# Two attention layers of a four-layer kernel: lead-in with partial loads and keys first, and banded queries without padding

### What is the reference?

```python
# _L1_attn_ref: 16 heads of 8
qkv = jnp.einsum('bsd,ed->bse', x, w_qkv)
q, k, v = jnp.split(qkv, 3, axis=-1)
...
q, k = _apply_rope(q, ...), _apply_rope(k, ...)
scores = jnp.einsum('bhqd,bhkd->bhqk', q, k) / sqrt(8)
attn = jax.nn.softmax(scores, axis=-1)
out = jnp.einsum('bhqk,bhkd->bhqd', attn, v)
```

```python
# _L1_ffn_ref, one of its two layers
q = l2norm(q) * qs;  k = l2norm(k) * ksc
q, k = rotary_xpos(q, k)
# local_attention: each window of queries sees its own and the previous window of keys
sim = jnp.einsum('bhwid,bhwjd->bhwij', bq, bk)
sim = jnp.where((i < j) | (i > j + WINDOW) | (j == -1), -max, sim)
attn = jax.nn.softmax(sim, axis=-1)
out = jnp.einsum('bhwij,bhwjd->bhwid', attn, bv)
x = x + o @ wo
```

### What was edited?

It does five things.

1. Layer 0's projection is no longer computed inside the normalization of the feed-forward behind it; it gets a block of its own (`project`), and the feed-forward becomes a step of its own.
2. `split_into_bf16` works on the four chunks of keys first, then on those of the queries. The third piece is computed on GpSimd and no longer on VectorE. As soon as the keys are stored, the first quarter of group 0's keys (heads j = 0) is loaded, and as soon as the first chunk of queries is stored, the first quarter of group 0's queries.
3. `grouped_attention` loads the rest of group 0 in quarters, and groups 1 and 2 only after the maxima of blocks 0 and 1 are laid out. The first tops wait for their own quarters.
4. The constants of group 0's buffers are set by GpSimd during the normalization ahead of the split.
5. In the banded layers the queries lie unpadded, [P, 4, T]. Their last operation writes 128 rows at once, and two of three clears are gone. A score matmul takes 64 rows (the rows of its head), and the order is such that even heads (rows 0 to 63, first bank) and odd heads (rows 64 to 127, second bank) alternate. Each matmul that ends a score signals, 16 signals a tile.

```diff
-        layer0_ffn(k, A, lambda c: [(w[:, 3, :], part(y, c))], lambda dve, c, ps: add_to_x(k, c, vec[:, 4:5])(dve, ps))
+        project(k, [("vector", [(w[:, 3, :], part(y, c))], P, CH, add_to_x(k, c, vec[:, 4:5])) for c in range(NC)])
...
 def layernorm(...)
+            @block.gpsimd
+            def _(pool):
+                for tile, value in fills:
+                    pool.memset(tile, value).then_inc(filled, 1)
...
+                if fills:
+                    sp.wait_ge(filled, len(fills))
...
 def split_into_bf16(...)
-    units = [(m, c) for m in range(2) for c in range(NC)]
+    units = [(m, c) for m in (1, 0) for c in range(NC)]
...
-                clear_group(pool, qs, ks, 0, cleared, 0)
+                for n, (m, c) in enumerate(units):
+                    pool.wait_ge(middle_done, n + 1)
+                    pool.tensor_tensor(pieces[:, m, 2, CH * c:CH * (c + 1)], rest[:, n % 2, :],
+                                       pieces[:, m, 1, CH * c:CH * (c + 1)], ALU.subtract).then_inc(low_done, 1)
...
+                    if n == NC + 1:
+                        sp.wait_ge(keys_stored, 16 * NC)
+                        for a, b in PIECE_PAIRS:
+                            r = 24 * a + 8 * b
+                            sp.dma_start(ks[r:r + 8, 0, 0, :], key_rows(pieces_dram, b, 0)[:, 0, :]).then_inc(first_keys[0], 16)
+                    if n == NC + 2:
+                        sp.wait_ge(query_stored, 16)
+                        for a, b in PIECE_PAIRS:
+                            r = 24 * a + 8 * b
+                            sp.dma_start(qs[r:r + 8, 0, 0, :, :], query_rows(pieces_dram, a, 0)[:, 0, :, :]).then_inc(first_queries, 16)
...
 def grouped_attention(...)
-                for g in range(BUFS):
-                    if g:
-                        sp.wait_ge(zeros_set, 2 * g)
-                    load_group(g)
+                for j in range(1, 4):
+                    for a, b in PIECE_PAIRS:
+                        r = 24 * a + 8 * b
+                        sp.dma_start(ks[r:r + 8, 0, j, :], key_rows(pieces_dram, b, 0)[:, j, :]).then_inc(first_keys[j], 16)
+                for c in range(1, NC):
+                    for a, b in PIECE_PAIRS:
+                        r = 24 * a + 8 * b
+                        sp.dma_start(qs[r:r + 8, 0, c, :, :], query_rows(pieces_dram, a, 0)[:, c, :, :]).then_inc(loaded[0], 16)
                 for b in range(blocks):
...
                     sp.wait_ge(laid_out, 48 * (b + 1))
+                    if b + 1 < BUFS:
+
+                        sp.wait_ge(zeros_set, 2 * (b + 1))
+                        load_group(b + 1)
...
                         if m == 0:
-                            pe.wait_ge(loaded[0], 16 * 18)
                             pe.wait_ge(v_copied, 4)
                             pe.wait_ge(ones_set, 1)
+                            pe.wait_ge(first_queries, 16 * 9)
+                        if m % (4 * NC) == 0:
+                            pe.wait_ge(first_keys[m // (4 * NC)], 16 * 9)
...
 def window_qk(...)
-                pool.memset(q_pad[64:P, :, 0, :], 0.0).then_inc(cleared, 1)
+                pool.memset(keys[:, :, 0:64], 0.0).then_inc(cleared, 1)
                 pool.wait_ge(cleared, 1)
-                pool.memset(q_pad[0:64, :, 1, :], 0.0).then_inc(cleared, 1)
-                pool.wait_ge(cleared, 2)
-                pool.memset(keys[:, :, 0:64], 0.0).then_inc(cleared, 1)
-                pool.wait_ge(cleared, 3)
...
-                        for rows, place in places:
-
-                            dve.scalar_tensor_tensor(out=place, in0=inv[rows, u % 2, :], scalar=1e12, in1=both[rows, u % 2, :],
-                                                     op0=ALU.min, op1=ALU.mult).then_inc(rotated, 1)
+                        place = queries[:, m, CH * c:CH * (c + 1)] if m < 4 else keys[:, m - 4, 64 + CH * c:64 + CH * (c + 1)]
+                        dve.scalar_tensor_tensor(out=place, in0=inv[:, u % 2, :], scalar=1e12, in1=both[:, u % 2, :],
+                                                 op0=ALU.min, op1=ALU.mult).then_inc(rotated, 1)
...
 def window_attention(...)
-                            for i in range(4):
-                                h = 4 * half + i
...
-                                pe.matmul(scores(t)[0:64, h, 0:64], q_first, own[:, 0:64], start=False, stop=False)
-                                pe.matmul(scores(t)[0:64, h, 64:P], q_first, before, start=False, stop=(i == 3))
-                                mm = pe.matmul(scores(t)[64:P, h, :], q_second, own, start=False, stop=(i == 3))
-                        mm.then_inc(scored, 1)
+                        for m in range(4):
+                            for r in range(2):
+                                for i in range(2):
+
+                                    rows, place = slice(64 * i, 64 * i + 64), 4 * i + m
+                                    q_half = queries[rows, m, P * t + 64 * r:P * t + 64 * r + 64]
+                                    own = keys[rows, m, 64 + P * t:64 + P * (t + 1)]
+                                    if r == 0:
+                                        pe.matmul(scores(t)[0:64, place, 0:64], q_half, own[:, 0:64], start=False, stop=False)
+                                        pe.matmul(scores(t)[0:64, place, 64:P], q_half, keys[rows, m, P * t:P * t + 64],
+                                                  start=False, stop=(m == 3)).then_inc(scored, 1)
+                                    else:
+                                        pe.matmul(scores(t)[64:P, place, :], q_half, own, start=False, stop=(m == 3))\
+                                            .then_inc(scored, 1)
...
-                        dve.wait_ge(scored, t + 1)
+                        dve.wait_ge(scored, 16 * (t + 1))
```

More of the change, by code:

```diff
@@ L173, in layernorm @@
 def layernorm(k, src, dst, eps, gain=None, bias=None, loads=(), late=(), late_landed=None, again=None, product=None, leave=None,
-              shift=None):
+              shift=None, fills=()):
     nc = k.nc
     spare = (k.s1, k.s2, k.s3, k.s4)
-    names = ("landed product_done left low_shifted high_shifted " + " ".join(n + "_0" for n in Norm.NAMES.split()) + " "
+    names = ("filled landed product_done left low_shifted high_shifted " + " ".join(n + "_0" for n in Norm.NAMES.split()) + " "
              + " ".join(n + "_1" for n in Norm.NAMES.split()))
-    with phase(nc, names, []) as (landed, product_done, left, low_shifted, high_shifted, *sems):
+    with phase(nc, names, []) as (filled, landed, product_done, left, low_shifted, high_shifted, *sems):
         if again:
@@ L612, in clear_group, with query_rows, key_rows, split_into_bf16 @@
     pool.wait_ge(cleared, before + 2)
-def split_into_bf16(k, qk_w, rope, temps, pieces, pieces_dram, qs, ks):
+def query_rows(pieces_dram, a, g):
+    return pieces_dram[0, a, 32 * g:32 * g + 32, :].rearrange("(j d) (c t) -> d c j t", d=8, t=CH)
+def key_rows(pieces_dram, b, g):
+    return pieces_dram[1, b, 32 * g:32 * g + 32, :].rearrange("(j d) t -> d j t", d=8)
+PIECE_PAIRS = [(a, b) for a in range(3) for b in range(3)]
+def split_into_bf16(k, qk_w, rope, temps, pieces, pieces_dram, qs, ks, first_keys, first_queries):
     nc = k.nc
-    units = [(m, c) for m in range(2) for c in range(NC)]
-    names = "straight_done turned_done by_cos by_sin rotated high_done rest_done middle_done low_done cleared stored"
+    units = [(m, c) for m in (1, 0) for c in range(NC)]
+    names = "straight_done turned_done by_cos by_sin rotated high_done rest_done middle_done low_done keys_stored query_stored stored"
     cos_part, sin_part, value, rest = (temps[:, 2 * n:2 * n + 2, :] for n in range(4))
     with phase(nc, names, []) as (straight_done, turned_done, by_cos, by_sin, rotated, high_done, rest_done, middle_done,
-                                     low_done, cleared, stored):
+                                     low_done, keys_stored, query_stored, stored):
         with nc.Block() as block:
@@ L636, in _ @@
                     there = pieces_dram[m, :, :, CH * c:CH * (c + 1)].rearrange("a p t -> p a t")
-                    sp.dma_start(there, pieces[:, m, :, CH * c:CH * (c + 1)]).then_inc(stored, 16)
-                sp.wait_ge(stored, 16 * len(units))
+                    sp.dma_start(there, pieces[:, m, :, CH * c:CH * (c + 1)])\
+                        .then_inc(keys_stored if m else query_stored if c == 0 else stored, 16)
+                sp.wait_ge(stored, 16 * (NC - 1))
             @block.tensor
@@ L650, in _ @@
             def _(dve):
-                for n in range(len(units) + 2):
+                for n in range(len(units) + 1):
                     if n < len(units):
@@ L672, in _ @@
                                           ALU.subtract).then_inc(rest_done, 1)
[L673 to L678, removed]
             @block.scalar
@@ L735, in softmax_schedule, with grouped_attention @@
     return order
```

(61 more changed lines are left out.)

8 lines of the change are left out of this document (4 added, 4 removed).

### What does the profiler show before the change?

How to read it: one execution, slowest core, us unless ns; L and a number is a source line. 1 busy time by engine, 2 the same in 40 slices (tenths; PEclk the granted TensorE clock), 3 DMA queues, 4 the chain that set the end, 5 groups by cost and what they waited for, 6 DMA issues and landing times. The chain is left out here.

```text
span 3375.8 us, 43633 instructions
## 1 busy us (share of the span) xinstructions
PE 2927.7 (87%) x15334; PEld 1346.2 (40%) x15334; DVE 2063.5 (61%) x3754; ACT 1739.2 (52%) x3498; POOL 367.0 (11%) x307
## 2 busy tenths in 40 slices
PE   6546999999997898988865699999999999969999
PEld 3211223322222373364322445545455454434444
DVE  4455999999953863964453376676666765733222
ACT  4304666666673563554432365575665755732222
POOL 0220000000002520520000201011010010004000
PEclk8757999999998998998887799999999999989999
DMA  0251020000001001100012211011010110034000
GB/s 21 74 58 20 1 26 4 1 1 1 1 1 46 26 2 42 34 2 7 10 61 62 51 26 38 1 39 30 10 38 9 30 38 1 1 101 75 0 0 13
DMA packets 70460, 84.68 MB, mean 25 GB/s; under 512 B 13242, under 2 KB 55652, under 8 KB 69732
## 3 DMA queue, kind: packets, MB, share of 16 engines
q1 hardware_dynamic: 64932, 74.56, 10.4%
q10 hardware_dynamic: 5312, 7.34, 0.7%
HBM read 52.23 MB, written 4.26 MB: 17 GB/s over the span
## 5 line engine op out<-in xcount | busy, mean ns | idle before, releaser
L897 ACT ACTIVATE probs_t<-psum 128x1024 f32<-128x1024 f32 x512 | 497.9, 1021 | 337.4 <-PE psum L878 337.2
L921 DVE TENSOR_REDUCE tops<-psum 128x1 f32<-128x512 f32 x960 | 606.8, 684 | 92.9 <-PE psum L851 89.3
L1845 ACT ACTIVATE probs<-psum,neg_max,unscale_l3a 128x512 f32<-128x512 f32 (+3 forms) x640 | 452.2, 713 | 114.1 <-DVE neg_max L1891 112.3
L1882 DVE TENSOR_REDUCE tops<-psum 128x1 f32<-128x512 f32 (+2 forms) x576 | 351.3, 619 | 164.7 <-PE psum L1736 161.7
L1763 PE MATMUL psum<-mats,probs 128*128 128x128 f32 x2176 | 335.1, 278 | 14.1 <-ACT probs L1845 4.9
L851 PE MATMUL psum<-ks_l1a,qs_l1a 96*128 96x512 bf16 x960 | 334.3, 388 | 3.7 <-DVE tops L921 3.7
L878 PE MATMUL psum<-qs_l1a,ks_l1a 99*128 99x512 bf16 x1024 | 305.0, 380 | 32.6 <-DMA qs_l1a<-max_pieces 31.8
L1763 PEld LDWEIGHTS psum<-mats,probs 128*128 128x128 f32 x2176 | 253.4, 141 | 178.0 <-issue 61.3
L1711 PE MATMUL psum<-probs_t,scratch 128*64 128x512 f32 (+3 forms) x1280 | 313.3, 555 | 4.9 <-ACT probs_t L1859 3.9
L867 PE MATMUL psum<-probs_t,scratch 128*32 128x512 f32 x2048 | 272.7, 605 | 0.6 <-ACT probs_t L897 0.6
L1732 PE MATMUL psum<-scratch,q_parts 128*128 128x512 f16 (+3 forms) x640 | 225.3, 352 | 52.2 <-ACT probs L1845 35.7
(11 more groups left out here) (348 smaller groups left out, 4475.4 us busy)
## 6 DMA issues: line engine op xcount, KB each, us to landing
xpos<-in_const_xpos SPq DMA_DIRECT2D x8, 1024.0 KB, 6.7
q_parts<-halves SPq DMA_DIRECT2D x128, 64.0 KB
scratch<-halves SPq DMA_DIRECT2D x128, 64.0 KB
k_low<-halves SPq DMA_DIRECT2D x128, 64.0 KB
xe_l3f<-combine_dram SPq DMA_DIRECT2D x4, 2048.0 KB, 14.6
qs_l1a<-pieces_dram SPq DMA_DIRECT2D x36, 128.0 KB
ks_l1a<-pieces_dram SPq DMA_DIRECT2D x36, 128.0 KB
w_l2f<-in_L_ffn_w ACTq DMA_DIRECT2D x2, 2048.0 KB, 11.2
```

What stands on the lines that cost most here:

```text
L897: act.activation(probs_t[:, n % 4, :], k.psum[:, 2 * CH * (n % 2):2 * CH * (n % 2) + 2 * CH], ACT.Exp, scale=8.0 ** -0.5).then_inc(exped, 1)
L921: dve.tensor_reduce(tops[:, b % 2, m // NC, m % NC:m % NC + 1], ring_bank(e), AX.X, ALU.max)\
L1845: act.activation(probs[:, b % 2, n % 4, CH * j:CH * j + w], k.bank(c % S_BANKS, w), ACT.Exp, scale=unscale[:, h:h + 1], bias=neg_max[:, n ...
L1882: dve.tensor_reduce(tops[:, n % 2, j:j + 1], bank, AX.X, ALU.max).then_inc(part_max, 1)
```

### How fast was the old version?

| | before |
|---|---|
| median of 3 runs | 3374.54 us (3373.56 to 3378.91) |
| the profiled execution | 3377.6 us, span 3375.8 us |
| TensorE busy with matmuls | 2927.7 us, 87% |
| VectorE busy | 2063.5 us, 61% |
| ScalarE busy | 1739.2 us, 52% |
| GpSimd busy | 367.0 us, 11% |
| DMA | 84.68 MB in 70460 packets |
| mean granted TensorE clock | 0.935 |

### What was predicted before the run?

It took the first attention's load-bound lead-in and the banded projection stages to hold what could be won. Terms -62 - 46 + 4 = -104 us gave 3270 us, range 3248 to 3300.

### Did it help?

Run time went down by 3.5%.

The kernel after takes 3257.05 us (median of 4 runs, 3253.9 to 3258.63) against 3374.05 us before (4 runs, 3372.86 to 3378.91): 117 us less, a ratio of 0.9649 with a 95% interval of 0.9633 to 0.9666.

What follows compares the result with a forecast made beforehand.

Steps and rivals of the forecast that it cites:

- Lead-in: Before the first softmax attention's exponent steps: earlier scoring and no queued row of maxima start them sooner, -62 us.
- Banded projection stages: Banded layers' projections: fewer clears and halved query writes leave TensorE binding, 89 us a stage, -46 us in two layers.
- Layer 0: Layer 0's projection as its own stage: costs about 8 us, shorter normalization gives back 4, estimate +4 us.
- Attention tiles: Banded layers' tiles: score matmuls may pair, but the loop of maximum, exponent and scaling keeps its period, 0 us.
- The other side: Banded tiles: row-half matmuls serialize, 32 tiles lose 6 us each, 3462 us; chance of slower 0.03.

### Why was the prediction nearly right in its sum and wrong in three of its terms?

The forecast was 3270 us, 104 us less, with a range of 3248 to 3300 us. The kernel took 3257.05 us. The main cause is the attention's lead-in, where the first quarter of keys and queries is loaded early and a small row of maxima no longer stands in the DMA queue behind the loads of two later groups of heads: its first exponent step came 66.5 us sooner after the start of its normalization, of the 123.7 us between the two traces. Next are the two banded projection stages with 39.9 us, then layer 0 with 9.9 us and the attention tiles of the banded layers with 6.7 us. That the sum is only 13 us off is in part luck: in the traces the lead-in gave 4.5 us more than forecast, layer 0 13.9 us more and the tiles 6.7 us more, and the banded projections, 6.1 us short, hid some of that.

**Lead-in (forecast -62 us, measured -66.5 us): right.** The forecast said that the first maxima gain 33 us, 2 us of a longer split already taken off, that the first step gains another 31 us, and that fills in the normalization cost 2 us. From the start of their stage the first maxima gained 35.6 us and the first step another 32.8 us; the normalization grew by 1.3 us and the split by 0.6 us. That the DMA queue held the first step is shown by two runs. With only the deferral of the later groups added to the kernel before, the wait of 31.75 us ahead of the first step vanished and the kernel took 3345.54 us instead of 3375.02 us. With the deferral alone taken out of the kernel after, the first maxima still began at 160.65 us, but the first step waited 40.17 us, and the kernel took 3301.54 us instead of 3257.05 us. Loading the first quarter early without the deferral would thus have left much of its gain in the queue. The gain of the first maxima is read from the traces: before, TensorE waited 38.20 us for the loads of the keys ahead of them, after, 2.06 us for ScalarE's copy of the values. No run took out the early quarters or the keys-first order alone. The deferred loads were forecast to come back nowhere; the exponent steps grew by 1.1 us of 740.

**Banded projection stages (forecast -46 us, measured -39.9 us): right in what binds, one stage mis-sized, one cause overlooked.** The forecast held that TensorE, with three matmuls of 2.57 us a unit, would bind in place of VectorE, and put the stage at 89 us; it takes 89.9 and 87.8 us. The error was to take the first layer's 112.3 us for both. The second took 105.3 us before. The 7 us between them match an idle time of GpSimd, 7.09 us from an entry of its queue named MODIFY_POOL_CONFIG at 1071.0 us to its first sum, which the second layer did not have, and the forecast put the late first sum down to the clears alone. With query writes split into 64 rows again the kernel took 22.2 us more, with the two clears put back 13.1 us more; by the lengths of the stages 19.4 and 11.7 us of the 39.9 us. If the two add up, 8.8 us are left, near those 7 us; no run had both. By the traces those 7 us went with the third piece of the attention split: as it is computed on GpSimd now, GpSimd's first operation of this kind and the MODIFY_POOL_CONFIG ahead of it (116.2 us) lie in the split, where GpSimd waits until 124.93 us for ScalarE anyway. The two kernels that kept the piece on VectorE had 7.09 and 7.65 us of this idle time in the first banded stage, those that moved it had none; a run that moves that piece back alone was not made.

**Layer 0 (forecast +4 us, measured -9.9 us): wrong, even in its direction.** The forecast counted a block of its own for the projection as 8 us of cost and 4 us given back by a shorter normalization. The block costs 7.3 us (62.40 - 55.12), as forecast. The term that failed is the 4 us: the fused stage of 37.3 us became a normalization of 20.7 us, 16.6 us less. It missed that the fused form had given up two of eight PSUM banks to the product, which left two banks in place of three for each normalization's centred chunks. With the projection separate but the banks kept at two, the kernel took 3269.61 us, 12.6 us more than with three. The matmul of chunk n + 2 then waits until VectorE has scaled chunk n, 2.16 to 2.34 us in four places against 0.20 and 0.37 us in two with three banks. Fusion itself saved 2.0 us by one trace each: 39.3 us without against 37.3 us with it, at two banks. The bank count is what paid for undoing it.

**Attention tiles (forecast 0, measured -6.7 us): right for the steady state, blind for its beginning.** From the third interval on, tiles follow at 6.07 us in both kernels, although the score and mask matmuls of a tile shrank from 2.96 to 1.78 us (from the start of the first to where TensorE goes idle: 1198.57 - 0.15 - 1195.46 and 1098.50 - 1.32 - 1095.40); the loop of maximum, exponents and scaling sets the pace, as forecast. The Trainium skill says in TensorEngine Tiling (Array Packing), Theoretical Speedup, that a contraction of at most 64 can go up to twice as fast; the trace shows less than that here, 1.66 times with the two mask matmuls, which are not split, and 1.85 times (2.31 to 1.25 us) without them. The 6.7 us lie at the ends of the stage. In the first layer the first tile's transposes begin 1.1 us sooner (8.82 us into the stage and not 9.95 us), the first two intervals between tiles were 6.94 and 6.59 us before and are 6.07 us now, which makes 1.4 us, and the part behind the last tile's transposes is 0.7 us shorter. Windows of the kernel before at the start of that stage (from and to, us, then busy time and instructions of TensorE's matmuls, its weight loads, VectorE, ScalarE and GpSimd, granted clock, DMA share, GB/s):

```profile
1169.00:1181.00 12.00, 10.06 (x111) 7.53 (x112) 4.41 (x6) 4.19 (x18) 1.71 (x3) 0.78 0.00 0
1181.00:1193.00 12.00, 11.92 (x181) 8.13 (x181) 7.24 (x10) 7.72 (x36) 2.44 (x4) 0.95 0.01 3
```

In the 12 us from 1181 us on, which hold most of those two intervals, TensorE is busy 11.92 us, so there it sets the pace and faster matmuls count. The granted clock was 0.78 in the first 12 us, but it was 0.78 in the first 11.5 us of the kernel after too, where it was back at 1.00 after six of them; how much is the shorter matmuls and how much the clock that came back sooner was not separated.

**The other side (serialized row halves, 3462 us) did not happen.** A tile has 24 score matmuls of the same columns before and after, and they took 1.25 us in place of 2.31 us; TensorE's wait for the scaling rose from 0.15 to 1.32 us a tile. So the halves overlap, as far as times can show it: no run put the heads in another order. The 6 us a tile of that forecast had no row behind it.

### What carries over to other kernels?

A small transfer that the next step needs should be issued ahead of bulk loads that are needed only blocks later; look at the idle time behind "DMA" in the first row of a loop, and at what was issued before it. When two stages share a code path, read both from the trace before doubling one: they had different limits at their start. Fusing a block into a pipeline also takes buffers from it, so count the PSUM banks that the fused form leaves; here one bank less for each normalization cost 11.3 us where fusion was worth 2.0 us. Look also at idle time of GpSimd behind a MODIFY_POOL_CONFIG: here 7 us of it delayed the first sum of one stage, and it was gone in the kernels whose first operation of that kind stood where GpSimd had to wait anyway.

### What did the runs show of the hardware that was not expected?

An operation of VectorE with both inputs in SBUF gets longer when it begins while GpSimd reads SBUF. In the split stage the third piece moved from VectorE to GpSimd, and this is what became of it (timeline of the kernel after):

```profile
136.99 0.68 DVE L691 TENSOR_TENSOR mixed_heads_l1a<-psum,mixed_heads_l1a 128x512 f32<-128x512 f32 x1
137.20 1.15 POOL L650 TENSOR_TENSOR scratch<-mixed_heads_l1a,scratch 128x512 bf16<-128x512 f32 x1 [1.89 <-ACT scratch L719]
137.75 1.15 DVE L697 TENSOR_TENSOR mixed_heads_l1a<-mixed_heads_l1a 128x512 f32<-128x512 f32 x1
```

GpSimd's operation runs from 137.20 to 138.35 us. VectorE's sum, with both inputs in SBUF, begins at 137.75 us and ends 0.55 us after GpSimd, at 138.90 us: 1.15 us instead of 0.69 us. In the same kernel the first two of the eight sums, which begin before GpSimd's first operation at 125.02 us, take 0.69 us, and the other six 1.15 to 1.17 us. The operation before it (L691), with one input in PSUM, begins 0.21 us before GpSimd's and keeps its 0.68 us. The source view of the sum in the kernel before, where GpSimd reads nothing in this stage:

```profile
L663 DVE TENSOR_TENSOR mixed_heads_l1a<-mixed_heads_l1a x8: 691/693/693, 129.4 to 150.9; 128x512 f32<-128x512 f32 x8
```

Four of those eight begin while GpSimd clears buffers (124.79 to 138.69 us), and they take no longer. One operation of five less on VectorE shortened a unit only from 3.19 to 3.05 us. The two writes of 64 rows that took 2.35 us together read the same way: the first began before GpSimd's sum (1024.18 against 1024.40 us in the run with split writes), and the second, after the 0.67 us that such a write takes at its shortest, during it. The Trainium skill says in SBUF — State Buffer, section "SBUF: two separate sides", that VectorE and GpSimd share a pair of ports as "an exclusive lock, not a bandwidth split", and that an operation of VectorE with two SBUF inputs contends for it with a GpSimd operation that reads SBUF. The traces agree to within 0.14 us: a sum held until GpSimd's end at 138.35 us would end 0.69 us later, at 139.04 us, and it ends at 138.90 us. No run here moved the third piece back, so its share in the split stage is read from the traces alone.
